# L2 messages: normalised rows scaled on ScalarE in place of VectorE

## The chip, the cores and the metric

The kernel runs on one core of a Trainium2 chip. The metric is the device time of one execution in microseconds, and the time of a kernel is the median of its runs. The core has five engines with instruction streams of their own: TensorE (matrix products; PE in the profile, its weight loads PEld), VectorE (DVE), ScalarE (ACT), GpSimd (POOL) and SyncE (SP). They meet only through semaphores: an instruction raises one when it ends, and another engine waits for its value.

## The reference

A graph with 3125 nodes of 160 features and 103,125 edges goes through four graph layers, L0 to L3, each with a layer norm ahead and a residual behind. L2 is an attention layer. For each edge it makes a message, and this is the part that the change is in (what is left out multiplies `w` with `ms`, `mv` and the edge's direction and concatenates the products to `ds`, `dv`):

```
ms = src_s[edge_src] + dst_s[edge_dst]
mv = src_v[edge_src] + dst_v[edge_dst]
h = silu(_ln(edge_scalars @ rw1 + rb1, rg1, rbe1))
h = silu(_ln(h @ rw2 + rb2, rg2, rbe2))
w = h @ rw3 + roff
...
ls, lv = _eq_lin(ds, dv, lin_ws, lin_bs, lin_wv)
```

with

```
def _ln(x, g, b):
    xc = x - x.mean(-1, keepdims=True)
    return xc * rsqrt(square(xc).mean(-1, keepdims=True) + EPS) * g + b
```

So an edge's 64 scalars go through a small network of two layers (the MLP), each with a layer norm over its 64 hidden values, and give 224 weights; the weights are multiplied into the gathered features of both ends, and a linear map makes scores and values of the result. A softmax over each node's edges and a weighted sum follow in later stages.

## The kernel before

The kernel is written with explicit instruction streams for each engine and semaphores between them; the order on an engine is that of the code. The stage in question is `message_phase`. Edges are cut into 808 tiles of 128, four tiles (`TG`) make a group of 512 edges, and the phase makes 202 steps, one for each group. The groups alternate between two buffers, `b` = 0 and 1, and the loop `periods` takes two steps a turn. A step has these parts; the names are those of the helpers in the code.

- MLP, laid ahead of its use. A bank of PSUM, `HB`, holds 8 slots of 64 columns: four for the second layer of the next group ("following") and four for the first layer of the group behind that ("after"), so that one square, one norm and one scaling serve both. TensorE's `layer` fills the bank (L1627), ScalarE's `square` squares it into `sq` (L1549), VectorE's `norm` sums the squares (L1419, L1420), works out the inverse root in 11 small operations on 8 columns (`inverse_root`, L1251 to L1256) and multiplies the bank by it into `xn` (L1422), which raises `norm_ready`. The mean needs no step, since the weights were centred at the start. The third product of the step runs between the small operations.
- TensorE's `turn` transposes `xn` (L1637), once for following and once for after; ScalarE's `hidden` applies scale, bias and silu (L1555). TensorE's `weights` makes the 224 weights of a tile (L1643).
- Per tile: VectorE's `product` (L1475, L1478, L1480) makes a row `R` of products, TensorE's `transpose` turns it (L1651), ScalarE's `turned_out` copies it out (L1562, L1563), TensorE's `linear` applies the linear map (L1662), ScalarE's `results` evacuates it (L1570 to L1572).
- Per group: VectorE's `finish` makes scores and `V` of the group before (L1488 to L1505), `geometry` prepares the next group's features (L1433 to L1460). ScalarE issues the DMA that stores the values (`store`, L1577), which waits for `V`, and the one that loads the directions (`turn`, L1544). GpSimd gathers the features of both ends, eight indirect DMAs a step (L1386, L1387); SyncE issues the loads.

What sets the order around the change is the helper `step` of each engine:

```
VectorE: product 0, product 1, norm (with product 2 inside), finish, product 3, geometry
ScalarE: square, turned_out 0, turned_out 1, results 0, hidden(following), turned_out 2, results 1,
         store, turn, hidden(after), turned_out 3, results 2, results 3
TensorE: layer, transpose 0, transpose 1, linear 0, turn(following), transpose 2, linear 1,
         turn(after), transpose 3, linear 2, weights 0 and 1 (following), linear 3
```

`weights` of tiles 2 and 3 follow the transposes of tiles 0 and 1. TensorE's next `layer` waits for `norm_ready` too, since it overwrites the bank that the scaling reads.

Of the kernel before, what the change touches and what calls it, by code (L numbers as in the profile page):

```python
# [7 lines left out]
ALU = mybir.AluOpType  # L8
ACT = mybir.ActivationFunctionType
AX = mybir.AxisListType  # L10

P = 128
# [1227 lines left out]
def inverse_root(nc, c, y, v, t, between=()):  # L1240

    between = iter(between)

    def link(instruction):
        wait = c.mark(instruction)
        next(between, None)
        wait()
    yi = y[:, :].bitcast(I32)  # L1250
    link(nc.vector.tensor_scalar(yi, v[:, :].bitcast(I32), 1, None, ALU.logical_shift_right))  # L1251
    link(nc.vector.tensor_scalar(yi, yi, -1.0, float(0x5F3759DF), ALU.mult, ALU.add))
    for _ in range(3):
        link(nc.vector.tensor_tensor(t[:, :], y[:, :], y[:, :], ALU.mult))
        link(nc.vector.scalar_tensor_tensor(t[:, :], t[:, :], -0.5, v[:, :], ALU.mult, ALU.mult))
        link(nc.vector.scalar_tensor_tensor(y[:, :], t[:, :], 1.5, y[:, :], ALU.add, ALU.mult))  # L1256
# [9 lines left out]
def message_phase(nc, T, D, S, table_s, table_d, direction5, values, scores):  # L1266
# [5 lines left out]


    H = 64
    names = ["w_loaded", "centred", "in_free0", "in_free1", "in_loaded0", "in_loaded1", "at_loaded0", "at_loaded1", "h_ready", "square_ready",
             "norm_ready", "tr_ready", "hid_done", "w_ready", "dve_step", "r_ready", "rt_ready", "rt_copied", "u_ready",
             "u_copied", "v_ready", "stored0", "stored1", "ones_ready", "turned_loaded0", "turned_loaded1"]
    with phase(nc, names) as s, ExitStack() as st:
        def sb(n, sh, dt=F32):
            return st.enter_context(nc.sbuf_tensor(f"msg_{n}", sh, dt))  # L1280
# [20 lines left out]
        xn = sb("xn", [P, 2 * TG, H])  # L1301
        sq = sb("sq", [P, 2 * TG, H])
        rstd, rad, tmp = sb("rstd", [P, 2 * TG]), sb("rad", [P, 2 * TG]), sb("tmp", [P, 2 * TG])
# [8 lines left out]
        HB, TB = T["bank"][0], T["bank"][1]  # L1312
# [9 lines left out]
        def halves(following, after):  # L1322

            return (0 if following else TG), (2 * TG if after else TG)

        def tile(i, b, t):
            return (i * 2 + b) * TG + t
# [12 lines left out]
        def periods(step, engine):  # L1340

            step(0, 0, (0, 1), (1, 0), None)
            with engine.Fori(0, last - 1) as k:
                loop_body(step, k)
            after_loop(step)

        with nc.Block() as block:
# [42 lines left out]
            def _(dve):  # L1390
# [24 lines left out]
                def norm(c, j, following, after, between=()):  # L1415

                    lo, hi = halves(following, after)
                    dve.wait_ge(s["square_ready"], j + 1)
                    c.link(nc.vector.reduce_sum(rstd[:, lo:hi], sq[:, lo:hi, :], AX.X))  # L1419
                    c.link(nc.vector.tensor_scalar(rad[:, lo:hi], rstd[:, lo:hi], 1.0 / H, EPS, ALU.mult, ALU.add))  # L1420
                    inverse_root(nc, c, rstd[:, lo:hi], rad[:, lo:hi], tmp[:, lo:hi], between)
                    nc.vector.tensor_tensor(xn[:, lo:hi, :], HB[:, lo * H:hi * H].rearrange("p (t h) -> p t h", h=H),  # L1422
                                            rstd[:, lo:hi].unsqueeze(2).to_broadcast([P, hi - lo, H]), ALU.mult).then_inc(s["norm_ready"], 1)

                def geometry(c, i, b, products=None):

# [80 lines left out]
                def step(i, b, following, after, k):  # L1507
                    c = links[0]
                    whole(product(i, b, 0))
                    whole(product(i, b, 1))  # L1510
                    between = product(i, b, 2)
                    if following:
                        norm(c, i * 2 + b + 2, following, after, between)
                    whole(between)
                    if k is not None:

                        whole(finish(c, *((k, 0) if b else (k, 1))))
                    whole(product(i, b, 3))
                    if following:
                        whole(geometry(c, *following, tile(i, b, 0)))  # L1520
                head = Chain(dve, s["dve_step"])
                norm(head, 0, None, (0, 0))
                whole(geometry(head, 0, 0))
                norm(head, 1, (0, 0), (0, 1))

                links = [head]
# [14 lines left out]
            @block.scalar  # L1541
            def _(act):
                def turn(i, b):
                    act.dma_start(turned[b][:, :, :], direction5[bass.ds((i * 2 + b) * P, P), :].rearrange("p (t k) -> p t k", k=5)).then_inc(turned_loaded[b], 16)  # L1544

                def square(j, following, after):
                    lo, hi = halves(following, after)
                    act.wait_ge(s["h_ready"], j + 1)
                    nc.scalar.activation(sq[:, lo:hi, :], HB[:, lo * H:hi * H].rearrange("p (t h) -> p t h", h=H), ACT.Square).then_inc(s["square_ready"], 1)  # L1549

                def hidden(i, b, n):
                    act.wait_ge(s["tr_ready"], 2 * (i * 2 + b) + n + 1)
                    for r in range(2):
                        rows = slice(r * H, (r + 1) * H)
                        ins = nc.scalar.activation(hT[n + n * b][r][rows, :], TB[rows, 0:GE // 2], ACT.Silu, scale=gb[rows, 2 * n:2 * n + 1], bias=gb[rows, 2 * n + 1:2 * n + 2])  # L1555
                    ins.then_inc(s["hid_done"], 1)

                def turned_out(i, b, t):
                    q = t % 2
                    act.wait_ge(s["rt_ready"], tile(i, b, t) + 1)  # L1560
                    act.wait_ge(s["u_ready"], tile(i, b, max(t - 1, 0)))
                    nc.scalar.activation(RT[q][:, 0:2 * P], RB[q][:, 0:2 * P], ACT.Copy)  # L1562
                    nc.scalar.activation(RT[q][0:96, 2 * P:3 * P], RB[q][0:96, 2 * P:3 * P], ACT.Copy).then_inc(s["rt_copied"], 1)  # L1563

                def results(i, b, t):
                    q = t % 2
                    act.wait_ge(s["u_ready"], tile(i, b, t) + 1)
                    if t == 0:
                        act.wait_ge(stored[b], 16 * i)
                    nc.scalar.activation(th[b][:, t, :], UB[q][:, 128:192], ACT.Tanh, scale=0.5)  # L1570
                    nc.scalar.activation(VV[b][:, t, 0:NS], UB[q][:, 192:256], ACT.Copy)
                    nc.scalar.activation(U[b][:, t, :], UB[q][:, 0:192], ACT.Copy).then_inc(s["u_copied"], 1)  # L1572

                def store(i, b):
                    g = i * 2 + b
                    act.wait_ge(s["v_ready"], g + 1)
                    act.dma_start(values[bass.ds(g * GE, GE), :].rearrange("(t p) f -> p t f", p=P), VV[b][:, :, :]).then_inc(stored[b], 16)  # L1577

                def step(i, b, following, after, k):
                    if following:  # L1580
                        square(i * 2 + b + 2, following, after)
                    turned_out(i, b, 0)
                    turned_out(i, b, 1)
                    results(i, b, 0)
                    if following:
                        hidden(*following, 1)
                    turned_out(i, b, 2)
                    results(i, b, 1)
                    if k is not None:

                        store(*((k, 0) if b else (k, 1)))
                        if following:
                            turn(*following)
                    if after:
                        hidden(*after, 0)
                    turned_out(i, b, 3)
                    results(i, b, 2)
                    results(i, b, 3)
                act.wait_ge(s["w_loaded"], 16 * loads)
                act.wait_ge(s["ones_ready"], 8)  # L1600
                turn(0, 0)
                turn(0, 1)
                square(0, None, (0, 0))
                hidden(0, 0, 0)
                square(1, (0, 0), (0, 1))
                hidden(0, 0, 1)
                hidden(0, 1, 0)
                periods(step, act)
                store(last, 1)
                for b in range(2):  # L1610
                    act.wait_ge(stored[b], 16 * S.pairs)
# [882 lines left out]
```

## Time and profile before

| | us |
|---|---|
| median of 3 runs | 9983.62 |
| lowest and highest run | 9974.56, 10001.74 |
| profiled execution | 9991.28 |
| its span, first to last instruction | 9989.5 |
| stretch from 3405 to 6190 us, which holds the messages of L2 | 2785 |
| busy in the whole span: TensorE, VectorE, ScalarE, GpSimd | 6448.2, 6630.9, 3220.4, 5093.1 |

The profile comes from one execution of the kernel. Its views show the busy time of engines in stretches, groups of instructions by line with what ended the idle time ahead of them, waits by pair of engines, and instructions in order of time. Times in a view count from the first instruction of the span. A line such as L1422 is a line of the kernel before. ScalarE's DMA issues stand as ACTq.

### The profile page before, as it was taken

The numbers are of one execution on the slowest core, as the hardware profiler recorded it, in microseconds if no ns is written. First come the engines' busy times: TensorE is split into PE (matmuls) and PEld (weight loads), VectorE is DVE, ScalarE is ACT, GpSimd is POOL, SyncE is SP. The second block draws the span as 40 slices with busy tenths as digits, with TensorE's granted clock in tenths as the row PEclk, the third lists the DMA queues.
The fourth block names the chain that finished last, engine by engine and source line by source line (L and its number), as shares of the span: only waits on it lengthen the run. The fifth ranks groups of instructions, "written<-read, shape, count | busy, mean of one in ns | idle before, by whom it ended". The sixth has DMA issues, their size and how long they took to land. (4 is left out here: it accounts for less than half of the span.)

```text
span 9989.5 us, 202595 instructions
## 1 busy us (share of the span) xinstructions
PE 6448.2 (65%) x43513; PEld 4536.5 (45%) x43514; DVE 6630.9 (66%) x18340; ACT 3220.4 (32%) x10775; POOL 5093.1 (51%) x4618
## 2 busy tenths in 40 slices
PE   5667644777851577777777776023265788888884
PEld 2444432555541366666666665010132444444443
DVE  4777753666643588888888887345442777777775
ACT  1000011100000255555555554010011566666663
POOL 2777761777762255655655554000120566666662
PEclk6888875666565588888888887555555899999997
DMA  2555552444446133333333333045513799999996
GB/s 67 151 151 153 152 158 68 115 115 115 114 117 71 47 82 81 84 83 83 84 84 83 83 82 81 26 145 159 135 21 122 152 167 167 167 167 167 167 167 163
DMA packets 1146106, 1148.60 MB, mean 115 GB/s; under 512 B 289249, under 2 KB 1033276, under 8 KB 1145670
## 3 DMA queue, kind: packets, MB, share of 16 engines
q0 software_dynamic: 306480, 560.26, 28.3%
q1 hardware_dynamic: 587094, 463.37, 16.5%
q10 hardware_dynamic: 252480, 124.41, 4.6%
q8 instruction: 17, 0.28, 0.0%
q14 instruction: 35, 0.29, 0.0%
HBM read 681.64 MB, written 469.01 MB: 115 GB/s over the span
## 5 line engine op out<-in xcount | busy, mean ns | idle before, releaser
L912 POOL DMA_INDIRECT agg<-L3p_msg,L3p_idx x832 | 1316.8, 1583 | 778.7 <-ACT L3p_msg L1026 589.7
L1386 POOL DMA_INDIRECT msg_Gs<-table_s,msg_mi x808 | 814.5, 1008 | 1147.4 <-DMA msg_y<-direction 961.9
L550 POOL DMA_INDIRECT L1u_G<-table_short,L1u_mi x912 | 898.2, 985 | 433.4 <-issue 254.1
L550 POOL DMA_INDIRECT L0u_G<-table_short,L0u_mi x912 | 901.9, 989 | 423.0 <-issue 238.9
L1387 POOL DMA_INDIRECT msg_Gd<-table_d,msg_mi x808 | 833.4, 1031 | 273.5 <-issue 273.5
L1662 PE MATMUL psum<-msg_wl,msg_RT 128*128 128x128 f32 (+1 forms) x4848 | 873.1, 329 | 57.2 <-ACT msg_RT L1563 52.6
L1079 PE MATMUL psum<-L3p_prod,L3p_S 128*128 128x480 f32 x1664 | 776.1, 590 | 160.8 <-ACT L3p_prod L1019 160.4
L1662 PEld LDWEIGHTS psum<-msg_wl,msg_RT 128*128 128x128 f32 (+1 forms) x4848 | 808.8, 242 | 120.3 <-ACT msg_RT L1563 92.2
L1019 ACT ACTIVATE L3p_prod<-L3p_prod,pair_y 128x64 f32<-128x64 f32 x2496 | 638.5, 336 | 468.3 <-DVE L3p_prod L962 466.9
L1637 PE MATMUL psum<-ident,msg_xn 128*128 128x128 f32 x808 | 233.2, 386 | 584.7 <-DVE msg_xn L1422 580.4
L1651 PE MATMUL psum<-ident,msg_R 128*128 128x128 f32 (+1 forms) x2424 | 508.3, 328 | 74.4 <-DVE msg_R L1480 69.2
L1026 ACT ACTIVATE L3p_msg<-psum 128x480 f32<-128x480 f32 x832 | 471.0, 570 | 245.7 <-PE psum L1079 157.2
L1065 PE MATMUL psum<-L3p_X,L3p_ST 128*128 x1664 | 419.4, 401 | 188.4 <-DVEq L930 185.9
L662 PE MATMUL psum<-L0u_wB,L0u_hidT 64*128 64x224 f32 x1824 | 288.2, 440 | 353.2 <-DVE L0u_prod L588 340.5
L662 PE MATMUL psum<-L1u_wB,L1u_hidT 64*128 64x192 f32 x1824 | 320.4, 489 | 275.7 <-DVE L1u_prod L590 268.5
L1079 PEld LDWEIGHTS psum<-L3p_prod,L3p_S 128*128 128x128 f32 x1664 | 302.6, 194 | 420.3 <-ACT L3p_prod L1019 367.7
L1995 POOL DMA_INDIRECT tp_part<-partial,last_row x100 | 99.9, 999 | 762.7 <-POOLq L73 607.4
L1065 PEld LDWEIGHTS psum<-L3p_X,L3p_ST 128*128 128x128 f32 x1664 | 338.7, 213 | 269.3 <-issue 258.4
L1948 PE MATMUL psum<-att_prod,att_S 128*32 128x168 f32 x1824 | 179.6, 484 | 417.7 <-DVE att_acc L1922 402.3
L1071 PE MATMUL psum<-L3p_wB,L3p_hidT 64*128 64x224 f32 x1664 | 433.6, 382 | 0.0
L628 ACT ACTIVATE L0u_hidT<-psum 128x256 f32<-128x256 f32 x228 | 87.6, 384 | 1046.3 <-PE psum L654 1037.4
L1071 PEld LDWEIGHTS psum<-L3p_wB,L3p_hidT 64*128 64x128 f32 x1664 | 283.8, 190 | 304.0 <-issue 301.1
(486 smaller groups left out, 16362.7 us busy)
## 6 DMA issues: line engine op xcount, KB each, us to landing
L3p_row<-in_rows SPq DMA_DIRECT2D x832, 128.0 KB
partial<-L0u_acc SPq DMA_DIRECT2D x228, 320.0 KB
values<-msg_V ACTq DMA_DIRECT2D x202, 320.0 KB
partial_count<-L1u_acc SPq DMA_DIRECT2D x228, 226.0 KB
att_V<-values ACTq DMA_DIRECT2D x456, 80.0 KB, 2.3
att_V<-values SPq DMA_DIRECT2D x456, 80.0 KB, 2.3
L3p_at<-in_tile SPq DMA_DIRECT2D x832, 32.0 KB
msg_at<-in_attr SPq DMA_DIRECT2D x202, 130.0 KB
```

The costliest lines, as they stand in the source:

```text
L550: pool.indirect_dma_start(G[m][:, j, :], None, table, bass.IndirectOffsetOnAxis(mi[m][:, j:j + 1], 0)).then_inc(gathered[m], 16)
L662: nc.tensor.matmul(W2[b][:, 2 * h + q, 0:W], hidT[b][rows, q * P:(q + 1) * P], wB[rows, :], start=True, stop=True).then_inc(s["w_ready"], 1)
L912: pool.indirect_dma_start(agg[t], bass.IndirectOffsetOnAxis(idx[b][:, t:t + 1], 0), msg[t][:, :], None, compute_op=ALU.add).then_inc(added ...
L1019: ins = nc.scalar.activation(prod[:, t, NS + B0 + NS * k:NS + B0 + NS * (k + 1)], prod[:, t, 0:NS], ACT.Copy, scale=T["pair_y"][:, k, bass ...
L1026: nc.scalar.activation(msg[t][:, :], AGG[t % 2][:, 0:MSG], ACT.Copy).then_inc(s["msg_ready"], 1)
L1065: nc.tensor.matmul(G4[:, t, 0:width], ST[b][:, t, :], X[:, bass.ds(n, 1), :].rearrange("p o f -> p (o f)"), start=True, stop=True).then_in ...
L1071: nc.tensor.matmul(W4[:, 2 * h + q, 0:W], hidT[b][rows, q * P:(q + 1) * P], wB[rows, :], start=True, stop=True).then_inc(s["w_ready"], 1)
L1079: nc.tensor.matmul(AGG[t % 2][:, 0:MSG], Sk[b][:, t, :], prod[:, t, NS:NS + MSG], start=True, stop=True).then_inc(s["agg_ready"], 1)
L1386: pool.indirect_dma_start(Gs[b][:, t, :], None, table_s, bass.IndirectOffsetOnAxis(mi[b][:, t:t + 1], 0)).then_inc(gathered[b], 16)
L1387: pool.indirect_dma_start(Gd[b][:, t, :], None, table_d, bass.IndirectOffsetOnAxis(mi[b][:, TG + t:TG + t + 1], 0)).then_inc(gathered[b], 16)
L1651: ins = nc.tensor.transpose(RB[q][0:n, k * P:(k + 1) * P], R[q][:, k * P:k * P + n], T["ident"][:, :])
L1662: ins = nc.tensor.matmul(UB[q][:, lo:hi], RT[q][0:n, k * P:(k + 1) * P], wl[0:n, k, :], start=(k != 1), stop=(k != 0))
```

## The change

VectorE no longer multiplies the bank by the inverse root; it raises a new semaphore, `scale_ready`, when the inverse root is there. ScalarE gets a helper `scale`, which waits for that semaphore and makes eight copies of 64 columns each (four in the first call of the phase and in the last), from the bank in PSUM to `xn`, each with its column of `rstd` as scale; the last one raises `norm_ready`. The helper stands behind the second `turned_out` and ahead of the first `results`.

```diff
@@ names
-    names = ["w_loaded", "centred", "in_free0", "in_free1", "in_loaded0", "in_loaded1", "at_loaded0", "at_loaded1", "h_ready", "square_ready",
+    names = ["w_loaded", "centred", "in_free0", "in_free1", "in_loaded0", "in_loaded1", "at_loaded0", "at_loaded1", "h_ready", "square_ready", "scale_ready",
@@ norm (VectorE)
-                    nc.vector.tensor_tensor(xn[:, lo:hi, :], HB[:, lo * H:hi * H].rearrange("p (t h) -> p t h", h=H),
-                                            rstd[:, lo:hi].unsqueeze(2).to_broadcast([P, hi - lo, H]), ALU.mult).then_inc(s["norm_ready"], 1)
+                    dve.sem_inc(s["scale_ready"], 1)
@@ ScalarE
+                def scale(j, following, after):
+                    lo, hi = halves(following, after)
+                    act.wait_ge(s["scale_ready"], j + 1)
+                    for t in range(lo, hi):
+                        ins = nc.scalar.activation(xn[:, t, :], HB[:, t * H:(t + 1) * H], ACT.Copy, scale=rstd[:, t:t + 1])
+                    ins.then_inc(s["norm_ready"], 1)
@@ step (ScalarE)
                     turned_out(i, b, 0)
                     turned_out(i, b, 1)
+                    if following:
+                        scale(i * 2 + b + 2, following, after)
                     results(i, b, 0)
@@ ahead of the loop (ScalarE)
                 square(0, None, (0, 0))
+                scale(0, None, (0, 0))
                 hidden(0, 0, 0)
                 square(1, (0, 0), (0, 1))
+                scale(1, (0, 0), (0, 1))
                 hidden(0, 0, 1)
```

On ScalarE, the first step of the loop's body before, from the square to the next hidden rows (`msg_RT` are the turned rows, `msg_th`, `msg_V` and `msg_U` the results of a tile, `msg_hT` the hidden rows; ISA and REGISTER_ALU are sequencer instructions):

```order
L1549 ACTIVATE msg_sq<-psum 128x512
L1560 ISA
L1562 ACTIVATE msg_RT0<-psum 128x256
L1563 ACTIVATE msg_RT0<-psum 96x128
L1560 REGISTER_ALU
L1562 ACTIVATE msg_RT1<-psum 128x256
L1563 ACTIVATE msg_RT1<-psum 96x128
L1569 REGISTER_ALU
L1570 ACTIVATE msg_th1<-psum 128x64
L1571 ACTIVATE msg_V1<-psum 128x64
L1572 ACTIVATE msg_U1<-psum 128x192
L1555 ACTIVATE msg_hT1a<-psum,msg_gb 64x256
```

and the same place now (lines below the change have moved by up to ten):

```order
L1548 ACTIVATE msg_sq<-psum 128x512
L1566 ISA
L1568 ACTIVATE msg_RT0<-psum 128x256
L1569 ACTIVATE msg_RT0<-psum 96x128
L1566 REGISTER_ALU
L1568 ACTIVATE msg_RT1<-psum 128x256
L1569 ACTIVATE msg_RT1<-psum 96x128
L1554 ACTIVATE msg_xn<-psum,msg_rstd 128x64 x8
L1576 ACTIVATE msg_th1<-psum 128x64
L1577 ACTIVATE msg_V1<-psum 128x64
L1578 ACTIVATE msg_U1<-psum 128x192
L1561 ACTIVATE msg_hT1a<-psum,msg_gb 64x256
```

Eight activations stand ahead of the first tile's results, and ahead of the hidden rows, which wait for TensorE's turn of what they write.

On VectorE, the end of the norm and the start of the finish in the same step before:

```order
L1254 TENSOR_TENSOR msg_tmp<-msg_rstd 128x8
L1255 SCALAR_TENSOR_TENSOR msg_tmp<-msg_tmp,msg_rad 128x8
L1256 SCALAR_TENSOR_TENSOR msg_rstd<-msg_tmp,msg_rstd 128x8
L1422 TENSOR_TENSOR msg_xn<-psum,msg_rstd 128x512
L1488 TENSOR_SCALAR msg_th0<-msg_th0 128x256
L1490 TENSOR_TENSOR msg_t3<-msg_U0,msg_turned0 128x384
L1494 TENSOR_TENSOR msg_th0<-msg_th0,msg_dots 128x256
```

and now:

```order
L1254 TENSOR_TENSOR msg_tmp<-msg_rstd 128x8
L1255 SCALAR_TENSOR_TENSOR msg_tmp<-msg_tmp,msg_rad 128x8
L1256 SCALAR_TENSOR_TENSOR msg_rstd<-msg_tmp,msg_rstd 128x8
L1487 TENSOR_SCALAR msg_th0<-msg_th0 128x256
L1489 TENSOR_TENSOR msg_t3<-msg_U0,msg_turned0 128x384
L1493 TENSOR_TENSOR msg_th0<-msg_th0,msg_dots 128x256
```

The finish follows the inverse root at once, and the rows of TensorE's stream are the same as before.

## Rows read from the trace of the kernel before

**Rows 1.** Busy time by engine: the stage, a long step, a short one, the longest.

```profile
core 0: us, PE busy (x) PEld busy (x) DVE busy (x) ACT busy (x) POOL busy (x), PEclk, DMA share, GB/s
3405.00:6190.00 2785.00, 2067.82 (x12880) 1863.22 (x12881) 2334.68 (x8274) 1414.79 (x5029) 1646.05 (x1615) 0.83 0.32 83
4648.79:4663.50 14.71, 11.06 (x64) 10.18 (x64) 11.65 (x42) 7.01 (x25) 9.48 (x10) 0.76 0.34 83
4663.50:4676.78 13.28, 9.75 (x64) 8.73 (x64) 11.47 (x43) 7.04 (x25) 7.53 (x8) 0.88 0.32 82
4523.96:4540.66 16.70, 15.32 (x64) 14.22 (x64) 11.95 (x42) 7.15 (x25) 10.19 (x12) 0.51 0.31 80
```

**Rows 2.** Waits, 3400 to 6190: who <- whom: us in all, times, longest.

```profile
POOL msg_Gs L1386 <- DMA msg_y<-direction: 961.9, 199, 293.4
...
PE psum L1637 <- DVE msg_xn L1422: 580.4, 203, 5.1
...
DVE msg_rstd L1419 <- ACT msg_sq L1549: 191.2, 202, 3.8
...
DVE msg_R L1475 <- PE psum L1643: 35.8, 49, 3.5
```

**Rows 3.** Timeline of a short step: start, us, engine, line, [idle before <- releaser].

```profile
4660.98 0.34 ACT L1572 ACTIVATE msg_U<-psum 128x192 f32<-128x192 f32 x1
...
4662.61 0.17 DVE L1256 SCALAR_TENSOR_TENSOR msg_rstd<-msg_tmp,msg_rstd 128x8 f32<-128x8 f32 x1
4662.81 0.69 DVE L1422 TENSOR_TENSOR msg_xn<-psum,msg_rstd 128x512 f32<-128x512 f32 x1
...
4663.75 0.66 PE L1637 MATMUL psum<-ident,msg_xn 128*128 128x128 f32 x2 [3.11 <-DVE msg_xn L1422]
...
4664.45 0.56 ACT L1555 ACTIVATE msg_hT1a<-psum,msg_gb 64x256 f32<-64x256 f32 x1 [3.12 <-PE psum L1637]
...
4665.02 0.56 ACT L1555 ACTIVATE msg_hT1b<-psum,msg_gb 64x256 f32<-64x256 f32 x1
...
4665.55 0.68 DVE L1505 TENSOR_TENSOR msg_V<-msg_U,msg_t 128x384 f32<-128x384 f32 x1
...
4666.37 0.22 ACT L1570 ACTIVATE msg_th<-psum 128x64 f32<-128x64 f32 x1 [0.21 <-PE psum L1662]
...
4666.51 0.41 ACTq L1577 DMA_DIRECT2D values<-msg_V  x1
4666.59 0.34 ACT L1572 ACTIVATE msg_U<-psum 128x192 f32<-128x192 f32 x1
...
4667.60 0.56 ACT L1555 ACTIVATE msg_hT0a<-psum,msg_gb 64x256 f32<-64x256 f32 x1 [0.67 <-issue]
...
4669.35 0.94 PE L1662 MATMUL psum<-msg_wl,msg_RT 128*128 128x128 f32 x6 [0.58 <-ACT msg_RT L1563]
...
4672.06 0.60 ACT L1549 ACTIVATE msg_sq<-psum 128x512 f32<-128x512 f32 x1 [1.17 <-PE psum L1627]
...
4672.69 0.69 DVE L1419 TENSOR_REDUCE msg_rstd<-msg_sq 128x8 f32<-128x512 f32 x1 [0.76 <-ACT msg_sq L1549]
...
4675.89 0.17 DVE L1256 SCALAR_TENSOR_TENSOR msg_rstd<-msg_tmp,msg_rstd 128x8 f32<-128x8 f32 x1
```

**Rows 4.** Timeline of the long step ahead of it, three rows.

```profile
4652.09 0.90 PE L1651 MATMUL psum<-ident,msg_R 128*128 128x128 f32 x3 [0.64 <-DVE msg_R L1480]
...
4654.31 0.27 ACT L1563 ACTIVATE msg_RT<-psum 96x128 f32<-96x128 f32 x1
...
4655.56 1.25 PE L1662 MATMUL psum<-msg_wl,msg_RT 128*128 128x128 f32 x6
```

**Rows 5.** Instructions of L1422 and L1019: ns min/median/max, first and last start.

```profile
L1422 DVE TENSOR_TENSOR msg_xn<-psum,msg_rstd x203: 424/691/692, 3411.5 to 6183.8; 128x512 f32<-128x512 f32 x100, 128x256 f32<-128x256 f32 x2
...
L1019 ACT ACTIVATE L3p_prod<-L3p_prod,pair_y x2496: 331/334/351, 7789.1 to 9819.6; 128x64 f32<-128x64 f32 x192
```

**Rows 6.** Timeline at 8000 us, ScalarE: six copies in a row.

```profile
7999.70 1.53 ACT L1019 ACTIVATE L3p_prod<-L3p_prod,pair_y 128x64 f32<-128x64 f32 x6
```

## The prediction

> **What bounds the kernel now.** The change touches one stage, the messages of L2, so I read that stage alone. The busy times of its stretch come first [rows 1]: 2785 us, VectorE 2335, TensorE 2068, ScalarE 1415. VectorE looks like the bound at 84%. The view of who waited for whom corrects this [rows 2]: VectorE waits 191.2 us, 202 times, at L1419 for ScalarE's square. So once in every step VectorE has nothing to do, 0.95 us on average, and the ring closes through other engines. TensorE waits 580.4 us in the same stage, 203 times, for the normalised rows (L1422): that is the same ring from the other side. GpSimd, which gathers, waits 961.9 us for its own loads, near 5 us a step, so it is no bound.
>
> The timeline of one step gives the ring [rows 3]. I count from the end of L1422, 4663.50. TensorE starts the turn of the rows at 0.25 and then goes on to its second linear; ScalarE can read that at 2.87 (L1570). VectorE meanwhile finishes V at 2.73 (L1505: 4665.55 + 0.68). The store of L1577 stands behind both in ScalarE's stream and starts at 3.01. Behind it ScalarE issues a second DMA, then makes the next hidden rows (4.10), evacuates the fourth tile, TensorE starts the fourth linear at 5.85 and then the next layer, ScalarE squares at 8.56, VectorE reduces at 9.19, works out the inverse root until 12.56 and scales until 13.28. Each link starts when the one ahead of it ends; ScalarE's second hidden call, 0.57 after the first, shows the same. The only choice is at 2.7 to 3.0, where a VectorE path (V) and a TensorE path (second linear) run side by side and the later one decides.
>
> There are 203 rows of L1422 from 3411.5 to 6183.8 [rows 5], 13.72 us a step. By the starts of those rows 143 steps take 13.29 us on average, 11 take 13.90, 42 take 14.76 and 6 take 16.63. In the longer kinds TensorE stays at half clock past the second linear: the granted clock is 0.88 of full speed (2.4 GHz) in the short step, 0.76 in the long one and 0.51, nearly all at 1.2 GHz, in the longest [rows 1]; VectorE then waits at L1475 for the weights matmul, 49 times in all [rows 2].
>
> **The change, part by part.** Removed: 203 multiplications on VectorE, 0.69 us each [rows 5]. VectorE's next work, the finish, starts earlier by at most that; I take 0.6 us, as neighbours on VectorE overlap a little. Added: on ScalarE eight copies with a scale from SBUF per step, behind a wait for VectorE's inverse root. Nothing that is issued to a DMA queue moves, and no DMA is added.
>
> The price of the copies. The trace of before has no copy of 64 columns from PSUM with a scale read from SBUF. The nearest row is L3's spread, L1019, the same instruction on 128x64 with such a scale, read from SBUF: 334 ns each [rows 5], and six of them in a row take 1.53 us [rows 6], so one starts (1.53 - 0.334) / 5 = 0.239 us after the other. Eight take 7 x 0.239 + 0.334 = 2.01 us. From below: activations of 128x64 from PSUM without such a scale take 0.22 us and start 0.11 us apart (L1570 to L1572, the second after it, 0.22 later [rows 3]); eight of these would take 7 x 0.11 + 0.22 = 1.0 us. From above: no overlap, 8 x 0.334 = 2.67 us. I take 2.01, since operation, size and scale are those of the row.
>
> On overlap a page may be weighed. L1555, with a scale and a bias read from SBUF, takes 0.56 us and its successor starts 0.57 later [rows 3]: no overlap at all. The Trainium skill (ScalarE: Activation LUTs, section "What ACT_TABLE_LOAD costs") says that successive ACTIVATEs overlap by about 93 ns and that each pointer operand adds about 93 ns. L1019 fits that, L1555 does not. By the page the eight copies would cost the 2.01 us that I take; by the behaviour of L1555 they would cost 2.67, which is the upper bound.
>
> The handover. VectorE signals after its last L1256. From ScalarE to VectorE a handover takes 0.03 us (square to reduce), from VectorE to TensorE 0.25 (L1422 to L1637) [rows 3]; I take 0.12. The inverse root ends at 4662.78, so before the rows were ready 0.72 us after it; now 0.12 + 2.01 = 2.13 us after it. **The rows come 1.41 us later.** ScalarE's eight copies fall where it idled 3.12 us for the turn [rows 3]; its share of busy time is no matter. The results of the first tile (L1570 to L1572, until 4661.32) now queue behind the copies, 0.56 us; the turn takes 0.95 us until ScalarE can use it (4663.50 to 4664.45), which hides them.
>
> What of 1.41 reaches the step. In a short step the TensorE path to the store moves by 1.41, while V comes 0.6 us earlier and stops mattering. Over the 143 short steps (the lines L1422, L1570 and L1577 of each) L1570 starts 2.69 and the store 2.97 after L1422 ends; without V the store would follow L1570 by 0.14, as in [rows 3], so 0.14 of the 1.41 is won back: +1.27 a step.
>
> In a long step [rows 4] the store does not decide. ScalarE has the fourth tile ready at 4654.58 (L1563), but the fourth linear starts at 4655.56, when TensorE is through with the slow matmuls ahead of it; that chain runs from L1422 on TensorE alone, but for 0.64 us in which it idles before L1651 for VectorE's fourth product. With that product ready 2 us earlier relative to the rows, the idle time goes. TensorE's records overlap by some 0.2 when nothing waits (0.64 idle can hide up to 0.85), so I take 0.75 of relief: 1.41 - 0.75 = +0.66 a step. The middle ones are of this kind too, with about the same relief: +0.7.
>
> Sum with the pattern of steps kept: 143 x 1.27 + 11 x 0.7 + 48 x 0.66 = 182 + 8 + 32 = +222 us. Without the gap TensorE may also return to full clock sooner, and the long steps may become short ones: 202 x (13.29 + 1.27) = 2941 against 202 x 13.72 = 2771, +170 us. Between the two I take +195. The profiled execution took 9991.28 us, 1.8 more than its span, and the median of the runs is 7.7 below it: 9991 + 195 = 10,186 against that execution, and **10,179 us** against the median.
>
> **The rivals.**
> *VectorE is the bound and the saving counts.* For it: 84% busy. If every step were set by VectorE's own work, 203 x 0.6 us would go: 9,984 - 122 = 9,862 us, faster. It decides only if the eight copies end no later than the old multiplication did, 0.6 us after the signal, or if the ring through ScalarE had over 1.4 us of slack; 202 waits at L1419 and eight copies of at least 1.0 us speak against it. Chance 0.05.
> *The copies are cheap.* At 1.0 us the rows come 0.40 later: 143 short steps at 0.40 - 0.14 = 0.26 make +37, and 59 others at 0.40 - 0.75 = -0.35 make -21. That is 10,000 us, no change. L1019 speaks against it. Chance 0.07.
> *The copies do not overlap.* 0.66 us more in each of 202 steps: 10,179 + 133 = 10,312 us. L1555 speaks for it, L1019 against. Chance 0.08.
> *TensorE is slow in every step.* It idles 2.8 to 3.1 us before each turn now and would idle over 4. Each step would then be a long one without its gap: 14.76 - 0.75 + 1.41 = 15.42, against 13.72, +343 us, 10,327 us. Against it: the second linear is at half speed in the short step already (the step's clock is 0.88, not 1), and the gap that followed it goes. Chance 0.09. The Trainium skill (TensorE: Matmul & The Clock Gate, section "HAM oscillation") says that a TensorE which idles between bursts is throttled and starts each burst cold; [rows 1] bear out that slow steps go with a low clock, not that a longer gap makes more of them.
>
> **How the numbers follow.** Forecast as worked out, 10,120 to 10,240: chance 0.69. With the cases above, 0.02 is left for something unseen. The range of 8 in 10 has to reach over the forecast's own and the dearer copies, and part of the clock's: 10,090 to 10,320 us; 9,862 and 10,000 lie outside. About 0.3% (30 us) is what a measurement of this kernel can tell from no change: faster 0.06, same 0.07, slower 0.87, the unseen shared out.
>
> **What would show it.** The eight copies some 2.0 us from first start to last end; TensorE's idle time before the turn of the rows up from 2.8 to 3.1 to over 4 us; VectorE's wait for the square up from 0.95 to over 2.5 us a step; its finish ended before the copies are; the store 0.14 us behind the second tile's L1570 in all steps; no idle time on TensorE before the fourth transposes; steps of 14.4 to 14.9 us and fewer in the tail; all other stages unchanged. It is wrong if the copies start or run otherwise than L1019 does, if VectorE's wait for the square shrinks, or if the granted clock of the stage falls well below 0.83.

## The result and the profile after

The changed kernel took 10,114.1 us in the median of 4 runs (10,101 to 10,121) against 9979.1 for the kernel before on the same chip: 1.0130 times as long, 95% interval 1.0113 to 1.0146. The forecast was 10,179. The two profiled executions (10,110.12 and 9991.28 us) lie 119 us apart, and the stage of the L2 messages accounts for all of that: from the reduce of one step to that of the next (L1419) it takes 14.34 us in the mean instead of 13.72, over 202 steps 124 us.

The busy times of the stage in the changed kernel, first one step of it, then the whole, answer to [rows 1]:

```profile
core 0: us, PE busy (x) PEld busy (x) DVE busy (x) ACT busy (x) POOL busy (x), PEclk, DMA share, GB/s
4804.30:4818.82 14.52, 10.56 (x66) 10.21 (x65) 11.07 (x40) 8.68 (x34) 7.65 (x8) 0.76 0.31 79
3405.00:6340.00 2935.00, 2058.88 (x12944) 1936.77 (x12944) 2222.21 (x8090) 1751.57 (x6671) 1606.97 (x1611) 0.83 0.31 79
```

These two stretches differ by 150 us, more than the steps do; from the first reduce to the last VectorE works 119 us less and ScalarE 330 more. The granted clock is 0.83 of full speed as before. The waits of the changed kernel (who <- whom: us in all, times, longest) answer to [rows 2]:

```profile
POOL msg_Gs L1386 <- DMA msg_y<-direction: 828.2, 199, 10.8
PE psum L1647 <- ACT msg_xn L1554: 811.5, 203, 5.8
ACT msg_xn L1554 <- DVEq L1422: 517.4, 203, 3.3
DVE msg_rstd L1419 <- ACT msg_sq L1548: 377.7, 203, 3.9
...
DVE msg_th L1487 <- DVE msg_rstd L1256: 57.0, 200, 0.3
DVE msg_R L1474 <- PE psum L1653: 54.3, 84, 5.4
...
PE psum L1661 <- DVE msg_R L1479: 3.0, 3, 1.6
```

TensorE waits 811.5 us for the rows instead of 580.4: 4.0 a step instead of 2.9. VectorE waits for the square 1.86 us a step instead of 0.95, 186 us more in all: the time taken from it has become waiting. One step of the changed kernel in order of time answers to [rows 3]:

```profile
4804.30 0.69 DVE L1419 TENSOR_REDUCE msg_rstd<-msg_sq 128x8 f32<-128x512 f32 x1 [1.95 <-ACT msg_sq L1548]
...
4807.53 0.17 DVE L1256 SCALAR_TENSOR_TENSOR msg_rstd<-msg_tmp,msg_rstd 128x8 f32<-128x8 f32 x1
...
4807.79 1.75 ACT L1554 ACTIVATE msg_xn<-psum,msg_rstd 128x64 f32<-128x64 f32 x8 [2.53 <-DVEq L1422]
...
4809.68 0.66 PE L1647 MATMUL psum<-ident,msg_xn 128*128 128x128 f32 x2 [3.96 <-ACT msg_xn L1554]
...
4810.20 0.68 DVE L1504 TENSOR_TENSOR msg_V<-msg_U,msg_t 128x384 f32<-128x384 f32 x1
4810.38 0.56 ACT L1561 ACTIVATE msg_hT2a<-psum,msg_gb 64x256 f32<-64x256 f32 x1 [0.39 <-PE psum L1647]
...
4810.78 1.49 PE L1672 MATMUL psum<-msg_wl,msg_RT 128*128 128x128 f32 x6
...
4812.30 0.22 ACT L1576 ACTIVATE msg_th<-psum 128x64 f32<-128x64 f32 x1 [0.22 <-PE psum L1672]
...
4812.52 0.41 ACTq L1583 DMA_DIRECT2D values<-msg_V  x1
...
4815.59 0.83 PE L1672 MATMUL psum<-msg_wl,msg_RT 128*128 128x128 f32 x6
...
4818.19 0.60 ACT L1548 ACTIVATE msg_sq<-psum 128x512 f32<-128x512 f32 x1 [1.17 <-PE psum L1637]
```

The inverse root ends at 4807.70, the copies start 0.09 later and take 1.75: the rows are ready 1.84 us after the inverse root instead of 0.72. V ends at 4810.88, long before the store; the store now follows the second linear alone (4812.30, 4812.52). That linear takes 1.49 us here, at 1.2 GHz (granted clock 0.50 while it runs), as in the short step before, whose row is

```profile
4664.84 1.49 PE L1662 MATMUL psum<-msg_wl,msg_RT 128*128 128x128 f32 x6
```

### The profile page after: what moved, and what is told of

Its sections match the earlier page's. It is cut to its first block and busy times, and to the rows that moved or that the text cites. A ratio compares the mean times of both kernels' runs of the same rounds, so it can differ in the third digit from the quotient of the medians.

```text
span 10108.4 us, 204212 instructions
## 1 busy us (share of the span) xinstructions
PE 6422.2 (64%) x43513; PEld 4597.6 (45%) x43514; DVE 6507.6 (64%) x18137; ACT 3554.0 (35%) x12391; POOL 5053.7 (50%) x4618
## 5 line engine op out<-in xcount | busy, mean ns | idle before, releaser
L1386 POOL DMA_INDIRECT msg_Gs<-table_s,msg_mi x808 | 794.1, 983 | 1307.3 <-DMA msg_y<-direction 1122.1
L1672 PE MATMUL psum<-msg_wl,msg_RT 128*128 128x128 f32 (+1 forms) x4848 | 897.4, 336 | 39.5 <-ACT msg_RT L1569 38.0
L1672 PEld LDWEIGHTS psum<-msg_wl,msg_RT 128*128 128x128 f32 (+1 forms) x4848 | 832.9, 249 | 97.1 <-ACT msg_RT L1569 83.2
L1019 ACT ACTIVATE L3p_prod<-L3p_prod,pair_y 128x64 f32<-128x64 f32 x2496 | 638.5, 335 | 427.7 <-DVE L3p_prod L962 427.6
L1647 PE MATMUL psum<-ident,msg_xn 128*128 128x128 f32 x808 | 237.6, 392 | 817.0 <-ACT msg_xn L1554 811.5
L1554 ACT ACTIVATE msg_xn<-psum,msg_rstd 128x64 f32<-128x64 f32 x1616 | 353.6, 330 | 517.4 <-DVEq L1422 517.4
L1647 PEld LDWEIGHTS psum<-ident,msg_xn 128*128 128x128 f32 x808 | 130.9, 196 | 858.3 <-issue 857.7
```

What stands on the lines that cost most here:

```text
L1019: ins = nc.scalar.activation(prod[:, t, NS + B0 + NS * k:NS + B0 + NS * (k + 1)], prod[:, t, 0:NS], ACT.Copy, scale=T["pair_y"][:, k, bass ...
L1386: pool.indirect_dma_start(Gs[b][:, t, :], None, table_s, bass.IndirectOffsetOnAxis(mi[b][:, t:t + 1], 0)).then_inc(gathered[b], 16)
L1647: ins = nc.tensor.transpose(TB[:, t // 2 * P:(t // 2 + 1) * P], slots, T["ident"][:, :])
L1672: ins = nc.tensor.matmul(UB[q][:, lo:hi], RT[q][0:n, k * P:(k + 1) * P], wl[0:n, k, :], start=(k != 1), stop=(k != 0))
```

## The experiments

Three theories stand against each other. A: a step is set by how late the rows are ready after the inverse root. Its rivals: B, VectorE's saving pays for part; C, the eight copies or their place in ScalarE's stream cost by themselves. The later runs ask what TensorE's clock has to do with it; A1 and A2 are the two sides in their expectations. "Before" is always the kernel before on the same chip. The runs come from several chips, on which it took 9979 to 10,000 us, so kernels are compared by their ratios. The table gathers all results; steps are counted from start to start of L1419's reduce, and the clock is that of the stretch from 3500 to 6100 us.

| kernel | us | ratio to before, 95% | mean step, us | steps under 13.6 / to 14.2 / to 15.4 / over | clock |
|---|---|---|---|---|---|
| before | 9979 to 10,000 | 1 | 13.72 | 140 / 14 / 42 / 6 | 0.83 |
| changed | 10,114 | 1.0130 (1.0113 to 1.0146) | 14.34 | 3 / 67 / 127 / 5 | 0.83 |
| one wide activation | 9968 | 0.9974 (0.9964 to 0.9984) | 13.61 | 152 / 5 / 27 / 18 | 0.83 |
| idle multiplication on VectorE | 10,113 | 1.0130 (1.0113 to 1.0147) | 14.29 | 3 / 90 / 104 / 5 | 0.84 |
| copies from SBUF | 10,163 | 1.0172 (1.0155 to 1.0189) | 14.57 | 2 / 35 / 165 / 0 | 0.84 |
| signal after four copies | 10,050 | 1.0060 (1.0043 to 1.0076) | 13.92 | 51 / 113 / 20 / 18 | 0.81 |
| results first | 10,122 | 1.0122 (1.0107 to 1.0138) | 14.33 | 3 / 73 / 118 / 8 | 0.84 |
| split VectorE, ScalarE | 9981 | 0.9983 (0.9974 to 0.9992) | 13.62 | 117 / 4 / 81 / 0 | 0.82 |
| before, multiplied twice | 10,310 | 1.0307 (1.0292 to 1.0323) | 15.24 | 3 / 26 / 78 / 95 | 0.73 |
| before, TensorE kept busy | 9903 | 0.9914 (0.9897 to 0.9930) | 13.25 | 202 / 0 / 0 / 0 | 1.00 |
| changed, TensorE kept busy | 9946 | 0.9957 (0.9941 to 0.9974) | 13.49 | 170 / 30 / 2 / 0 | 0.98 |
| split, TensorE kept busy | 9839 | 0.9855 (0.9838 to 0.9871) | 12.95 | 202 / 0 / 0 / 0 | 0.99 |
| twice, TensorE kept busy | 10,055 | 1.0062 (1.0045 to 1.0079) | 13.96 | 4 / 191 / 7 / 0 | 1.00 |

**One wide activation** takes the lateness away without taking the work back to VectorE.

```diff
-                    for t in range(lo, hi):
-                        ins = nc.scalar.activation(xn[:, t, :], HB[:, t * H:(t + 1) * H], ACT.Copy, scale=rstd[:, t:t + 1])
-                    ins.then_inc(s["norm_ready"], 1)
+                    nc.scalar.activation(xn[:, lo:hi, :], HB[:, lo * H:hi * H].rearrange("p (t h) -> p t h", h=H), ACT.Copy, scale=rstd[:, lo:lo + 1]).then_inc(s["norm_ready"], 1)
```

> The changed kernel, but ScalarE scales the whole bank in one activation of 512 columns with the first slot's root for all eight slots (the other seven roots are left out of the scaling). Theory A: a step is set by how late the normalised rows are ready after the inverse root (0.72 us before the change, 1.84 now). One activation ends about 0.8 us after the inverse root, so the rows come about as before, while V comes 0.6 us earlier: 9,900 to 9,970 us, at or below the kernel before (9,979). Rival C: what costs is that work stands in ScalarE's stream ahead of the first tile's results, or the handover through ScalarE as such: well above 9,980, nearer to the changed kernel's 10,114.

It took 9968 us, 22 less than the kernel before on its chip (9990). The rows are ready 0.78 us after the inverse root. The handover to ScalarE and the place in its stream do not cost; the length of what stands there does. The gain, 0.26%, is at the small end of what A expected (9 to 79 us): 18 of its steps take over 15.4 us, against 6 before.

**An idle multiplication on VectorE** gives VectorE its old work back.

```diff
                     dve.sem_inc(s["scale_ready"], 1)
+                    c.link(nc.vector.tensor_tensor(idle[:, lo:hi, :], even[:, lo:hi, :], rstd[:, lo:hi].unsqueeze(2).to_broadcast([P, hi - lo, H]), ALU.mult))
```

> The changed kernel, and VectorE does one more multiplication of 128x512 (0.69 us, from a constant tile in SBUF into a tile that nobody reads) right after it has signalled ScalarE, so VectorE's saving is given back. Theory A: VectorE's saving is worth nothing, since its finish and fourth product are done before TensorE asks for them: 10,114 within 20 us. Rival B: the 0.6 us saved on VectorE pays for part of the later rows, and without it the loss would be larger: up to 10,114 + 202 x 0.6 = 10,235 us.

10,113 us, 1.0130 times the kernel before, as the changed kernel without it. In the changed kernel the 0.69 us saved on VectorE are worth nothing, and B falls.

**Copies from SBUF** ask why the copies are cheaper than L1019's.

```diff
-                        ins = nc.scalar.activation(xn[:, t, :], HB[:, t * H:(t + 1) * H], ACT.Copy, scale=rstd[:, t:t + 1])
+                        ins = nc.scalar.activation(xn[:, t, :], sq[:, t, :], ACT.Copy, scale=rstd[:, t:t + 1])
```

> The changed kernel, but the eight copies read the squares in SBUF instead of the bank in PSUM (so squares are scaled in place of the values); addresses stay fixed. It asks why the copies start 0.197 us apart and last 0.324 where L3's, which the prediction went by, start 0.239 apart and last 0.334. If the source is the reason (PSUM is cheaper to read for ScalarE): 0.24 apart, 2.0 us for the eight, and by theory A about 0.25 us more a step, 10,150 to 10,175 us. If the fixed addresses are the reason (L3's scale has an address from a register): 0.197 apart still, 10,114 within 20 us.

The timeline of this kernel, eight copies in one row:

```profile
4809.81 2.02 ACT L1554 ACTIVATE msg_xn<-msg_sq,msg_rstd 128x64 f32<-128x64 f32 x8 [2.56 <-DVEq L1422]
```

and all its copies (ns min/median/max, first and last start):

```profile
L1554 ACT ACTIVATE msg_xn<-msg_sq,msg_rstd x1616: 331/333/348, 3410.1 to 6353.9; 128x64 f32<-128x64 f32 x180
```

From SBUF eight take 2.02 us, to 0.01 what L1019 had said, and from PSUM 1.75: the source is the reason, not the fixed address. By the ratios (1.0172 and 1.0130) the kernel takes some 42 us more than the changed one, 0.21 a step, most of the 0.27 by which its rows are later, as A has it. By the starts of their rows the copies follow each other at 0.239 us from SBUF and at 0.197 from PSUM (the first of eight takes some 0.015 more), 42 ns apart. The Trainium skill (VectorE: DVE Perf Modes, section "The TRN2 errata") gives ScalarE 224 cycles of fixed cost from SBUF and 172 from PSUM, 43 ns apart at its 1.2 GHz, and says that the latency from SBUF shows between instructions. These runs agree: 42 ns from start to start, and only 9 in the median length of one copy. Taken 8 times off the 2.01, the 43 ns make an estimate of 1.67 us by that page; 1.75 was measured.

**A signal after four copies** starts TensorE's turn earlier, with all eight copies still made.

```diff
+                    results(i, b, 0)
                     if following:
                         scale(i * 2 + b + 2, following, after)
-                    results(i, b, 0)
...
+                        if t == TG - 1:
+                            ins.then_inc(s["half_ready"], 1)
...
-                    pe.wait_ge(s["norm_ready"], g + n + 1)
+                    pe.wait_ge(*((s["half_ready"], g + 1) if n else (s["norm_ready"], g + 1)))
```

> The changed kernel with two edits: the first tile's results stand ahead of the scaling, and the four copies that TensorE's first turn needs raise a semaphore of their own, so the turn starts after four copies instead of eight. All eight copies are still made. Theory A: the rows for the first turn are ready 1.0 us after the inverse root instead of 1.84; against the kernel before that is 0.3 later, with V earlier and the idle time ahead of the fourth transposes gone: 9,950 to 10,010 us. Rival C (ScalarE's eight copies cost by their number, wherever the turn starts): 10,090 to 10,114 us.

It took 10,050 us, 1.0060 times the kernel before: half of what the change had cost comes back. That lies between A's range and C's. Its timeline shows where the rest stays:

```profile
4796.43 1.74 ACT L1554 ACTIVATE msg_xn<-psum,msg_rstd 128x64 f32<-128x64 f32 x8 [1.34 <-DVEq L1422]
...
4797.49 0.66 PE L1650 MATMUL psum<-ident,msg_xn 128*128 128x128 f32 x2 [3.10 <-ACT msg_xn L1554]
4798.19 0.56 ACT L1564 ACTIVATE msg_hT2a<-psum,msg_gb 64x256 f32<-64x256 f32 x1
...
4798.59 1.49 PE L1675 MATMUL psum<-msg_wl,msg_RT 128*128 128x128 f32 x6
...
4800.11 0.22 ACT L1579 ACTIVATE msg_th<-psum 128x64 f32<-128x64 f32 x1 [0.22 <-PE psum L1675]
```

The turn starts 1.06 us after the first copy, while ScalarE still copies; but TensorE is at 1.2 GHz (granted clock 0.50), its second linear takes 1.49 us, and ScalarE waits for it as before (0.22). And 18 steps take over 15.4 us. They are the steps whose third and fourth linear are slow (over 1.2 us). The other steps of this run bear the reading out: 83 with only the second linear slow take 13.63 us in the mean, 16 with no slow one 12.96.

**Results first** is the order alone.

```diff
+                    results(i, b, 0)
                     if following:
                         scale(i * 2 + b + 2, following, after)
-                    results(i, b, 0)
```

> The changed kernel with one edit: ScalarE's results of the first tile stand ahead of the scaling instead of behind it. Theory A: those results (0.56 us) are hidden in either place, behind the copies by TensorE's turn and ahead of them by the wait for the inverse root: 10,114 within 20 us, perhaps some 10 lower where the turn is quick. Rival C (they delay the hidden rows where the change put them): 202 x up to 0.5 us less, down to 10,010 us.

10,122 us, 1.0122 times the kernel before against 1.0130: the place of the first tile's results is of no matter. After this run and the wide activation, C has only the number of copies left, and that number is what makes the rows late.

**The split** lets each engine scale half.

```diff
-                    dve.sem_inc(s["scale_ready"], 1)
+                    if following:
+                        nc.vector.tensor_tensor(xn[:, 0:TG, :], HB[:, 0:TG * H].rearrange("p (t h) -> p t h", h=H),
+                                                rstd[:, 0:TG].unsqueeze(2).to_broadcast([P, TG, H]), ALU.mult).then_inc(s["half_ready"], 1)
...
-                    for t in range(lo, hi):
+                    for t in range(TG, hi):
```

> VectorE multiplies the four slots that TensorE's first turn needs (half the width) and signals; ScalarE makes the four copies of the other half after that, for the second turn; the first tile's results stand ahead of the copies. Theory A: the rows for the first turn are ready about 0.45 us after the inverse root, 0.27 earlier than in the kernel before, and V is 0.3 earlier too: 202 x 0.25 to 0.4 us less than before, 9,895 to 9,930 us. Rival C (copies on ScalarE cost by themselves): half of the loss of eight copies, about 10,045 us. Rival B (VectorE's time counts): half of its saving, 9,979 - 202 x 0.3 = 9,918 us; this run does not tell A from B, the one with an idle multiplication does.

It took 9981 us, 0.9983 of before: a far smaller gain than A expected. The table says why: 117 steps take 13.06 us in the mean, as expected, but 81 are in the class to 15.4, against 42 before; in 78 of these 81 the fourth linear takes over 1.2 us.

**Multiplied twice** makes the rows late without ScalarE.

```diff
+                    c.link(nc.vector.tensor_tensor(xn[:, lo:hi, :], HB[:, lo * H:hi * H].rearrange("p (t h) -> p t h", h=H),
+                                                   rstd[:, lo:hi].unsqueeze(2).to_broadcast([P, hi - lo, H]), ALU.mult))
                     nc.vector.tensor_tensor(xn[:, lo:hi, :], HB[:, lo * H:hi * H].rearrange("p (t h) -> p t h", h=H),
```

> The kernel before with VectorE's multiplication made twice, so the rows come 0.7 us later (1.4 us after the inverse root) and no work goes to ScalarE. Everything of VectorE behind it is 0.7 us later too. Theory A: lateness alone costs. V is then late as well as the turn, so short steps get the whole 0.7: 202 x 0.55 to 0.7 us more, 10,090 to 10,125 us, about what the change itself costs with 1.12 us of lateness. Rival C (what costs is the move to ScalarE): not more than 10,000 us.

10,310 us, 310 over the kernel before on its chip and over twice what A expected: 95 of the steps take over 15.4 us, and the clock falls to 0.73. In this run and in the split A has the sign and misses the size, and each time slow steps are what it misses.

**TensorE kept busy.** Four runs put products that nobody reads where TensorE idles ahead of the turn, eight in the kernel before and the split, twelve in the other two.

```diff
                     linear(i, b, 0)
+                    for _ in range(8):
+                        nc.tensor.matmul(TB[:, 2 * P:3 * P], T["ident"][:, :], T["ident"][:, :], start=True, stop=True)
                     if following:
                         turn(*following, 1)
```

> The kernel before, and TensorE makes eight products of the identity with itself (nobody reads them) between the first linear and the turn, where it idles 2.8 us a step. Theory A1: the long steps, and the half speed of the second linear in short ones, come from this idle time, after which the granted clock is 1.2 GHz. With work in it the clock stays at 2.4 GHz, the long steps go, and V alone sets the store: steps of 13.1 to 13.3 us instead of 13.72 in the mean, 202 x 0.45 to 0.6 us less, 9,870 to 9,900 us against 9,980 to 10,000, and a granted clock of the stage over 0.95 instead of 0.83. Rival A2: long steps come from VectorE's late fourth product, not from the idle time: no change within 20 us, or some us more where the products hold up the turn.

> The changed kernel with twelve such products in the idle time of 4.0 us. It asks what the change costs with the clock taken out. Theory A1: the second linear is quick, and ScalarE itself (hidden rows, third tile, then the second tile's results) decides when the store starts, about 4.2 us after the inverse root instead of 3.7 in a short step before: 13.8 us a step instead of 14.34, 9,990 to 10,030 us, some 120 us over the kernel before with its own products, as much as the change costs without them. Rival A2: the loss was mostly TensorE's slow stretch after a longer idle time: with full clock the change costs less than 50 us, below 9,950 us.

> The scaling split between VectorE (half for the first turn) and ScalarE (the other half), with eight products of the identity in TensorE's idle time. Without them this split has two kinds of steps, 110 of 193 near 13.0 us and 83 near 14.5. Theory A1: the slow kind goes: 12.9 to 13.05 us a step, 9,825 to 9,860 us. Rival A2: both kinds stay, 9,970 to 9,995 us.

> The kernel before with VectorE's multiplication made twice (which alone took 10,310 us, +310, where 0.7 us of lateness in 202 steps is 141), and twelve products of the identity in TensorE's idle time. Theory A1: the surplus over 141 us comes from steps at 1.2 GHz; at full clock a step is 13.27 + 0.73 = 14.0 us, 202 x 0.73 = 147 us over the kernel before with its own products (9,903): 10,040 to 10,060 us. Rival A2: VectorE itself is the bound here, whatever the clock: over 10,200 us.

The stretch from 3500 to 6100 us in the kernel before with these products:

```profile
3500.00:6100.00 2600.00, 2043.77 (x15653) 1840.38 (x15653) 2252.55 (x8038) 1355.67 (x4897) 1616.15 (x1560) 1.00 0.33 86
```

and in the changed kernel with them:

```profile
3500.00:6100.00 2600.00, 2174.46 (x16942) 2014.26 (x16940) 2115.77 (x7705) 1648.70 (x6353) 1582.27 (x1541) 0.98 0.33 85
```

The clock (the number behind the five busy times) is 1.00 and 0.98 instead of 0.83, and in the kernel before all steps become short ones, 13.25 us: 9903 us. So the slow steps of these four kernels come from TensorE at 1.2 GHz after idle time, and A2 falls for the kernel before, for the split (9839 us, one kind of step) and for the doubled multiplication (1.0062 less 0.9914 of the time before, 148 us, where 0.73 us of lateness in 202 steps is 147). For the change A2 holds: with the clock up it costs 43 us (9946 less 9903 on the same chip), not 135. The two kernels hold different numbers of products, twelve and eight, and what makes up the 43 us was not taken apart. The second linear of the changed kernel in this run:

```profile
4801.01 1.75 ACT L1554 ACTIVATE msg_xn<-psum,msg_rstd 128x64 f32<-128x64 f32 x8 [2.50 <-DVEq L1422]
...
4803.60 0.83 PE L1672 MATMUL psum<-msg_wl,msg_RT 128*128 128x128 f32 x6
...
4804.75 0.41 ACTq L1583 DMA_DIRECT2D values<-msg_V  x1
```

0.83 us instead of 1.49; the store starts 3.74 us after the first copy instead of 4.73.

## Why the prediction came out as it did

**Right: the ring.** That the rows come later and VectorE's saving is worth nothing is what the idle multiplication and the wide activation show: 10,113 and 9968 us. That the results of the first tile are hidden on either side is shown by their reordering.

**Missed: the price of the copies.** "I take 2.01, since operation, size and scale are those of the row" left out the source. From PSUM eight take 1.75. With a handover of 0.09 instead of 0.12 the rows come 1.12 us later, not 1.41. The same working with 1.12 gives 143 x 0.98 + 59 x 0.37 = 162 us for the pattern kept and 202 x (13.29 + 0.98) - 2771 = 111 for long steps gone; the middle is 136, and 135 was measured. So the term that was mis-sized is the lateness; the rest of the sum held about as well as its two cases allow. That the middle fits so closely is in part luck: the stage alone grew by 124 us, and neither case describes the steps that came. In the mean over the steps V ends 3.16 us after the inverse root instead of 3.50, 0.34 earlier and not 0.6, and the store starts at 4.55 instead of 3.69: 0.86 of the 1.12 us reaches it.

**Right: the relief of long steps.** TensorE waits ahead of its transposes for VectorE's products 3 times, 3.0 us in all. In the kernel before it was

```profile
PE psum L1651 <- DVE msg_R L1480: 67.7, 135, 1.6
```

The kinds of steps did not just shift by it, though: 127 of 202 lie between 14.2 and 15.4 us, and 5 of the longest are left. The fourth linear, which takes over 1.2 us in 42 steps of the kernel before, does so in 5 of the changed one; those 5 are the longest.

**Missed in the signs to look for.** VectorE's wait for the square was to exceed 2.5 us a step and is 1.86: the rows are less late, 0.28 a step stand ahead of L1487, which now waits for the last L1256 itself, and 0.27 at L1474 for the weights matmul. "Its finish ended before the copies are" was a slip: V ends 3.18 us after the inverse root, the copies 1.84. It ends before the store needs it, which is what the sum used. TensorE's idle time of over 4 us came out at 4.0, steps of 14.4 to 14.9 at 14.34 in the mean.

**Not seen: where the loss sits.** The prediction carried the half-speed linear along as a fixed length and gave the clock only a rival of its own. The mean clock was not worse than before (0.83), so that rival did not come true; but some 90 of the 135 us (135 less 43) go when TensorE is kept busy. In the kernel before V hid the slow second linear; with the rows late it is the path. The steps of either trace, sorted by which linears take over 1.2 us (slow), bear this out:

| kernel | second slow, fourth quick | second and fourth quick |
|---|---|---|
| before, third quick | 125 steps of 13.36 us | 8 steps of 13.38 us |
| before, third slow | 18 steps of 14.09 us | none |
| changed, third quick | 63 steps of 14.39 us | none |
| changed, third slow | 106 steps of 14.36 us | 20 steps of 13.76 us |

Before, a slow second linear cost nothing by itself; now the steps that have it are some 0.6 us longer, in 169 steps 103 us by this estimate, near the 90. A slow third one adds nothing to that. At full clock the change costs 43 us.

## What to carry to other kernels

Work that moves off a busy engine is priced by when its result is there, not by the busy time that is freed: eight small activations take longer than one wide multiplication, and their reader waits for the last. When one path of a ring gets slower, ask what stands behind it at a low clock and was hidden so far. Where an idle gap in TensorE's stream leaves it at half speed, filling the gap with products that nobody reads can be worth trying before the order of the other engines is changed: here it took 0.9% off the kernel before.

## What the runs showed of the hardware

Scaled copies of 128x64 in a row start 0.197 us apart from PSUM and 0.239 from SBUF, with nearly equal median durations (324 and 333 ns). TensorE's granted clock in this stage was 0.83 with 2.9 us of idle time a step, 0.83 with 4.0, and 1.00 with eight products put into the 2.9 us. The split gained little without the products: its fast steps went from 13.32 to 13.06 us, and its slow ones rose from 48 to 81, all of them again quick with the products; which steps turn slow was not predicted and stays open. The split with TensorE kept busy, 9839 us, is 1.45% below the kernel before and 2.7% below the changed one, and is the fastest version tried.
